# Ring sizes of a six-convolution pipeline: five input slots, four far tiles assembled on the chip

## What was changed

The input's near ring goes from 4 to 5 slots and its far ring from 5 to 6. Four far tiles of the input, not three, are put together on the chip: near tile 4 is now loaded in quarters at the start, before the first whole far tile, which is tile 4 and no longer tile 3. One slot each is given up by near rings 3, 4 and 5, by far ring 3 and by the ring of column-pair sums of level 4.

```diff
--- before.py
+++ after.py
@@ -24,7 +24,7 @@
 
 SHARED = (2, 4)
 
-COPIED = 3
+COPIED = 4
 
 SHARED_STEP = 2
 
@@ -47,11 +47,11 @@
 SPARE = STEPS - 3
 
 TURNED = (0, 0, 1, 1, 0, 0, 1)
-NEAR = (4, 3, 3, 4, 4, 3)
-FAR = (5, 3, 4, 4, 5, 2)
+NEAR = (5, 3, 3, 3, 3, 2)
+FAR = (6, 3, 4, 3, 5, 2)
 SUMS = 3
 PAIR_SUMS = 2
-NEAR_SUMS = {2: 2, 4: 3}
+NEAR_SUMS = {2: 2, 4: 2}
 
 REDUCE = True
```

## What the kernel has to compute

```python
def _conv2d_same(x, w, b):
    y = jax.lax.conv_general_dilated(x, w, window_strides=(1, 1), padding=((1, 1), (1, 1)), dimension_numbers=('NCHW', 'OIHW', 'NCHW'))
    return y + b[None, :, None, None]
# layers 0, 1, 2, each with its own weights
out = _conv2d_same(x, w1, b1)
out = jax.nn.relu(out)
out = _conv2d_same(out, w2, b2)
x = out + x
# layer 3: S = 512, init_L = 512
rel = jnp.tril(idx[:, None] - idx[None, :]).astype(jnp.float32)
pos = jnp.maximum(rel.max(axis=-1), threshold)[:, None]
nd = jnp.log(jnp.abs(c * rel) + 1.0) / (jnp.log(jnp.abs(c * pos) + 1.0) + EPS)
h = jax.nn.relu(nd[..., None] * W1[0] + b1)
bias = jnp.einsum('qkm,mh->qkh', h, W2) + b2
return x + bias.transpose(2, 0, 1)[None]
```

## The kernel as it stood

| what | value |
|---|---|
| median of 3 runs | 528.38 us (525.89 to 528.71) |
| the profiled execution: time, span | 523.97 us, 522.2 us |
| spans of the 8 cores | 517.9 to 522.2 us |
| TensorE busy | 512.2 us (98%) |
| VectorE / ScalarE / GpSimd busy | 333.1 / 369.8 / 373.8 us (64 / 71 / 72%) |
| DMA queue q1 | 52.85 MB, 31.0% of 16 engines' span |
| chain that ended last | PE 89%, ACT 5%, DMA 2%, issue 2% |

### Its profile

How to read it: one execution, slowest core, us unless ns; L and a number is a source line. 1 busy time by engine, 2 the same in 40 slices (tenths; PEclk the granted TensorE clock), 3 DMA queues, 4 the chain that set the end, 5 groups by cost and what they waited for, 6 DMA issues and landing times.

```text
span 522.2 us, 26570 instructions; the slowest of 8 cores (517.9 to 522.2 us)
## 1 busy us (share of the span) xinstructions
PE 512.2 (98%) x12032; PEld 386.2 (74%) x12032; DVE 333.1 (64%) x368; ACT 369.8 (71%) x435; POOL 373.8 (72%) x357
## 2 busy tenths in 40 slices
PE   8979999999999999999999999999999999999996
PEld 2435655777888888888888888888888888887573
DVE  4244765677686667776667676667676568884424
ACT  2855777766766767666767766776766788767993
POOL 2333598797678888888889888889888686685521
PEclk9998999999999999999999999999999999999999
DMA  8993432332123332223333322333121121121124
GB/s 199 254 279 114 146 103 84 123 115 91 53 118 125 123 123 84 99 73 119 125 124 93 107 66 110 125 124 122 46 83 45 43 64 43 45 63 64 45 103 143
DMA packets 16240, 55.01 MB, mean 105 GB/s; under 512 B 2336, under 2 KB 3104, under 8 KB 16128
## 3 DMA queue, kind: packets, MB, share of 16 engines
q1 hardware_dynamic: 15840, 52.85, 31.0%
q10 hardware_dynamic: 288, 0.46, 0.3%
HBM read 35.15 MB, written 18.16 MB: 102 GB/s over the span
## 4 chain that ended last, share of the span: by engine, by line
PE 89%; ACT 5%; DMA 2%; issue 2%; DVE 1%; POOL 0%; SPq 0%; DVEq 0%; ACTq 0%; POOLq 0%
PE ps L447 85%; PE ps L380 4%; DMA near<-x 1%; ACT near L544 1%; ACT hidden L544 1%; ACT far L575 1%; ACT near L568 1%; DMA far<-kept 1%; ACT far L618 1%; DVE near L700 1%; DVE near L669 0%; ACT near L563 0%; POOL far L481 0%; ACT shared_sb L555 0%; POOL far L497 0%
## 5 line engine op out<-in xcount | busy, mean ns | idle before, releaser
L447 PE MATMUL ps<-near,w 64*32 64x512 f32 (+1 forms) x5256 | 479.7, 501 | 3.7 <-issue 3.7
L447 PE MATMUL ps<-far,w 64*32 64x512 f32 (+1 forms) x5256 | 473.5, 502 | 0.9 <-POOL far L497 0.3
L481 POOL COPY far<-near 32x1028 f32<-32x1028 f32 x283 | 307.1, 1086 | 114.4 <-ACT near L563 61.8
L447 PEld LDWEIGHTS ps<-near,w 64*32 64x32 f32 x5256 | 268.0, 107 | 65.2 <-issue 21.3
L447 PEld LDWEIGHTS ps<-far,w 64*32 64x32 f32 x5256 | 253.3, 106 | 52.8 <-issue 14.6
L700 DVE SCALAR_TENSOR_TENSOR near<-ps,small_sb,far 128x512 f32<-128x512 f32 x128 | 92.6, 773 | 60.2 <-PE ps L447 59.2
L563 ACT ACTIVATE near<-near 128x1024 f32<-128x1024 f32 x57 | 60.4, 1060 | 85.8 <-DVE near L669 85.8
L669 DVE TENSOR_TENSOR near<-ps,shared_sb 128x1024 f32<-128x1024 f32 x57 | 74.7, 1311 | 47.4 <-ACT shared_sb L555 31.8
L700 DVE SCALAR_TENSOR_TENSOR far<-ps,final_bias,far 128x512 f32<-128x512 f32 (+1 forms) x66 | 45.4, 731 | 54.0 <-PE ps L447 53.9
L723 DVE TENSOR_REDUCE near_sums<-near 128x512 f32<-128x1024 f32 x57 | 71.3, 1251 | 6.2 <-DVE near L700 5.5
L471 POOL TENSOR_TENSOR far_sums<-far 128x512 f32<-128x512 f32 x57 | 62.6, 1098 | 13.4 <-ACT far L583 3.6
(11 more groups left out here) (34 smaller groups left out, 106.2 us busy)
## 6 DMA issues: line engine op xcount, KB each, us to landing
out<-far SPq DMA_DIRECT2D x31, 514.0 KB, 3.8
near<-x SPq DMA_DIRECT2D x29, 514.0 KB, 4.6
far<-x SPq DMA_DIRECT2D x29, 514.0 KB, 3.8
near<-x SPq DMA_DIRECT2D x12, 128.5 KB, 5.8
far<-kept SPq DMA_DIRECT2D x10, 128.5 KB, 2.7
w<-weights SPq DMA_DIRECT2D x5, 192.0 KB, 8.0
kept<-near SPq DMA_DIRECT2D x14, 64.2 KB, 5.3
large_sb<-large SPq DMA_DIRECT2D x1, 527.0 KB, 9.2
```

Of the source, the lines that this page charges most:

```text
L447: mm = pe.matmul(tile, w_sb[c][half(h), i, t, cut, :], src[half(h), f // 2, first:first + count], start=start and L < CONVS, stop=stop)
L481: nc.gpsimd.tensor_copy(out=far(L, k)[q, :, :], in_=near(L, k + 1)[q, :, :]).then_inc(quads_in(L, k), 16)
```

## Timing with the edit

Change in run time: +0.39%.

Over 20 runs each, the changed kernel takes 528.39 us (median) where the kernel before takes 527.06 us; the ratio is 1.0039, with a 95% interval of 1.0021 to 1.0058. By that ratio the change costs 2.1 us, clear of the noise and under half a per cent; the two medians differ by 1.3 us. The forecast was 1.2 us slower, 529.6 us from a start of 528.4. In the two profiled executions the spans of the eight cores have a mean of 520.45 us before and 522.40 us after.

A forecast was written before the change was run, and what follows sets the result against it. TensorE, busy for 98% of the span, was taken as the bound. Start 1.5 to 2 us, end 0.4, less about 1 swallowed by the later stop: 528.4 + 1.2 = 529.6 us, range 525.5 to 534.

The forecast's parts named there:

- The copy ahead of the first eviction: At the start, ScalarE's fourth-tile copy waits for near tile 4, 2.2 us later; the two evictions end near 18.4, not 16.18.
- The wait of TensorE for that bank: At the start, job four of convolution 0 wants the bank near 17 us and waits about 1.5 us.
- Weights of convolution 1 late: At the start, these weights come behind one more tile, holding the next job about 2 us in all, not on top.
- The stop of 3.74 us: TensorE's stop in the middle of a job, read as late instructions; expected to stay, swallowing about 1 us of new wait.
- The small ring at the end: Near ring 5 with two slots: eviction of convolution 4, step 28 waits for convolution 5, step 26; 0.4 us.
- No cost in the steady order: In the steady order no ring slot given up is felt; each freed slot's last reader is at least one job ahead.
- The strongest way to the other side: The 3.74 us stop and slow clock after it shrink as loads are spread otherwise: 524.5 us; faster given 0.2.

## Review

### Why the prediction was right in its size, and where it missed

The change makes the kernel 0.39% slower, about 2 us; the forecast said 1.2 us slower and gave a range that holds it. The main cause is the start. Convolution 5, step 0 starts 1.34 us later on the mean of the cores (92.75 to 94.09 us), and the mean span of the profiled executions grows by 1.95 us; on a later chip the mean over the runs grew by 2.55 (+-0.75). Two things of the larger input ring act there: ScalarE has a fourth copy in its queue, which waits for near tile 4 ahead of the first eviction (the copy of a job's result out of PSUM), and one input tile more is asked for ahead of what is loaded or stored later. With the copy moved behind the first eviction, the small stores of level 1 ahead of the next load and the slot of the last ring given back, the kernel won 1.2 us (+-1.0) of the 2.55; for the other half no cause is shown. That the size agrees is in part luck: one foreseen wait did not come, one that came was not foreseen.

- **The copy ahead of the first eviction: right, to a tenth.** One tile at 237 GB/s was to move it by 2.2 us; it moved by 2.0 (13.72 to 15.74). The wait of TensorE for that bank was put at 1.5 us, from wanting it near 17 us; its own figures (a start at 9.44 and three jobs of 2.7 us) give 17.5 and a wait of 0.9. The profile shows 0.71 us of idle time on the mean, and the end of convolution 1, step 0, as VectorE's first residual addition has it, comes 1.55 us later (22.66 to 24.21).
- **Weights of convolution 1 late: wrong.** Behind one tile more they were to hold the next job by 2 us in all, not on top. No core shows a wait for them there.
- **A gate not seen.** The eviction of convolution 0, step 3 writes a slot that the small stores of level 1 must have read. It started at 22.90 us and now starts at 25.34, waiting for the stores on six of eight cores (up to 4.1 us), and TensorE stands 1.06 us ahead of the job behind it, where it stood 0.17. The prediction weighed the larger backlog for weights and instructions, but not for the small stores, though on five of eight cores of the kernel before this eviction already waited for them last. With three tiles put together in the new rings, two tiles more than before stand ahead of the stores, and this eviction started 4.0 us later than with the old loads on the same cores and at the same clock (0.81).
- **The stop of 3.74 us, read as instructions that come late, as a sponge: right.** TensorE goes on 1.2 to 1.5 us after the end of a packet of 16,384 bytes of instructions, on all cores of both traces. The stop was to stay and swallow about 1 us. It stays (2.70 us on the mean before, 1.79 after), and of the 2.4 us by which the third residual addition is late (30.63 to 33.07), 1.1 are left at the fourth (43.11 to 44.23). The other way round: with the copy behind the first eviction, the small stores ahead of the next load and the ring's slot back, the third addition starts 1.9 us sooner than in the changed kernel beside it (31.58 against 33.48), the fourth no sooner (45.89 against 45.70), and the stop is 3.45 in place of 2.43 us, with a low clock after it on seven of eight cores in place of four.
- **The small ring at the end: right.** Near ring 5, with two slots in place of three, was to make one late eviction wait, for 0.4 us. ScalarE's idle time ahead of that rectification is 0.37 us before and 0.76 after (longer by 0.3 to 0.55 us on seven cores, by 0.04 on core 0), and 0.38 when near ring 5 has its third slot back.
- **No cost in the steady order: right.** From convolution 5, step 0 to that rectification it is 396.2 us before and 396.7 after, 0.4 of it the ring.
- **The strongest way to the other side did not come.** It was that the stop and the slow clock after it would shrink. The stop did shorten, by 0.9 us, and the low clock cost an estimated 0.55 in place of 0.97 us (busy time times 1 - granted clock, up to 50 us), but TensorE's waits ahead of the stop had grown by 1.6 us.

Against the 2.1 us that the ratio gives, the total was too small by 0.9 us. The term missing from it is the stores' gate: the late copy and the gate together made the third addition 2.4 us late, where 1.5 to 2 were forecast.

What stays open is how the cost of the start divides. ScalarE's copy moved behind the first eviction gained 0.7 us (+-0.85) and left a wait of 3.12 us for the stores' gate. The stores moved ahead of one load, alone, lost 0.8 (+-0.8). With the stores ahead, moving the copy and giving the ring its slot back gained 2.0 us (+-0.9), 0.4 of it the ring's; so the copy does cost once the gate is open. All three together still left 1.3 us (+-0.9) against the kernel before. The loads asked for one step later, with the copy left where it was, left 1.1 us (+-1.3) where the changed kernel had left 2.55 (+-0.75), so the extra tile may cost as much. No run separates the two beyond its interval.

That the stop is a wait for instructions is shown by the packets: in all seven traces at full clock, on every core on which TensorE stood more than 0.2 us at that place, it went on 1.1 to 1.6 us after the end of the instruction packet before it. It falls at the same matmul in every kernel, with no semaphore in the middle of that job, while the DMA engines are 81% busy or more, and with the late copy alone it vanished on three cores that had stood 3 to 4 us just ahead of it, where two others (3.35 and 4.76 us) kept 0.2 and 1.1 us of it. What holds the packet back is not shown: the packet itself took 0.9 to 1.6 us, and on core 6 of the kernel before it began 1.6 us into the stop. The Trainium skill, page "Runtime: NRT & Kernel Launch", section "Instruction fetch mechanics", says that each engine's sequencer fetches its instructions over a DMA queue of its own, in blocks of 16 KiB, and that this cost is "mostly hidden". The page of the profile agrees with the block (95 instruction packets, 1.56 MB, 16.4 KB each), but this one fetch is not hidden, at 2.70 us. The Trainium skill, page "DMA: Bandwidth & Descriptors", section "Queues, rings and completion order", has each DMA engine take turns between queues packet by packet, by which a block of instructions should not wait for all that the load queue holds. That would speak against the stop growing with every tile; the kernel with the loads one step later, whose stop ended 1.5 us after that of the kernel before on another chip, can't decide it.

### What to carry to other kernels

Before making an input ring deeper, list what is issued behind the loads and has an early reader, small stores that free a slot above all. Here one tile more in the queue moved the eviction that waits for such stores by 2.4 us, at a gate that had hardly held TensorE (0.17 us) though five of eight cores already met it; the trace before shows such a gate if every core is read and not the slowest alone. And where a long stop follows the waits that are to be removed, measure at a point behind it, and over many runs: here three mended waits were worth 1.9 us ahead of the stop, nothing behind it in one execution of each, and 1.2 us (+-1.0) over all runs.

### What the runs showed of the hardware

- TensorE waited for its own instructions while the load queue kept the DMA engines busy: 2.70 us on the mean of the kernel before, and it went on 1.2 to 1.5 us after the end of the 16,384-byte packet. In the timeline this stands as idle time put down to "issue"; the packet stands in the DMA view under q8.
- TensorE's granted clock fell to 0.50 in or after the stops of 3.23 and 3.74 us shown above. It did not go by length alone: a core of the kernel before that stopped for 3.26 us kept a clock of 1.00, one that stopped for 2.16 us had a mean of 0.73 over 36 to 42 us.
- In some executions several cores of a chip take 4 to 5 us more in the steady part than the others, at a granted clock of 1.00. In the second trace of the changed kernel core 3 takes 401.1 us from convolution 5, step 0 to the last rectification (95.7 to 496.8) and core 5 takes 396.4 (92.9 to 489.3). Spans of the kernel before show such pairs of cores too (527.0 and 527.3 us beside 518.9 to 522.0 in one execution, clocks 0.994 and up), so it isn't the change; what it is wasn't tried. It is twice the effect studied here, and the reason to compare means of cores and points in the start.
